# A block's own rows, times beta: four transposes of scaled rows instead of four matmuls with diag(beta)

## The edit

The tile that ScalarE prepares for block b is now `beta * h` (the four chunks of the block's own rows, each row scaled by its beta) instead of diag(beta), and TensorE adds it into the sums as four fp32 transposes against the identity. Block 0 keeps its matmuls with the diagonal.

```diff
             def add_own_rows(b):
 
                 if b >= 2:
                     pe.wait_ge(msg_ready, b - 1)
-                pe.wait_ge(diagonal_ready, b + 1)
+                pe.wait_ge(own_rows_ready, b + 1)
                 pe.wait_ge(h_ready, group_of(b * QUAD) + 1)
                 for a in range(QUAD):
-                    mm = pe.matmul(sub(agg_ps[:, b % 2, :], a), msg[:, b * QUAD + a, :], diagonal[:, a, :], start=a == 0,
-                                   stop=False)
-                mm.then_inc(diagonal_used, 1)
+                    if b == 0:
+                        mm = pe.matmul(sub(agg_ps[:, 0, :], a), msg[:, a, :], own_rows[:, a, :], start=a == 0,
+                                       stop=False)
+                    else:
+                        mm = pe.matmul(sub(agg_ps[:, b % 2, :], a), own_rows[:, a, :], ident[:, :], start=a == 0,
+                                       stop=False, is_transpose=True)
+                mm.then_inc(own_rows_used, 1)
...
-            def set_diagonal(b):
+            def set_own_rows(b):
 
                 if b:
-                    act.wait_ge(diagonal_used, b)
+                    act.wait_ge(own_rows_used, b)
+                    act.wait_ge(h_ready, group_of(b * QUAD) + 1)
                 for a in range(QUAD):
                     c = b * QUAD + a
-                    scale_op = act.activation(diagonal[:, a, :], ident[:, :], ACT.Identity, scale=cols_sb[:, c:c + 1])
-                scale_op.then_inc(diagonal_ready, 1)
+                    source = msg[:, c, :] if b else ident[:, :]
+                    scale_op = act.activation(own_rows[:, a, :], source, ACT.Identity, scale=cols_sb[:, c:c + 1])
+                scale_op.then_inc(own_rows_ready, 1)
```

More of the change, by code:

```diff
@@ L79 @@
 DVE_OWN = 15
-ACT_DIAGONAL = 8
+ACT_OWN_ROWS = 8
 ACT_LOAD = (3, 5)
@@ L159, in gnn_kernel @@
         ident = sb("ident", [P, P])
-        diagonal = sb("diagonal", [P, QUAD, P])
+        own_rows = sb("own_rows", [P, QUAD, P])
         ones = sb("ones", [P, 1])
@@ L214, in gnn_kernel @@
         g_lo_ready = sem("g_lo_ready")
-        diagonal_ready = sem("diagonal_ready")
-        diagonal_used = sem("diagonal_used")
+        own_rows_ready = sem("own_rows_ready")
+        own_rows_used = sem("own_rows_used")
         degrees_summed = sem("degrees_summed")
@@ L459, in neighbour_sums, with add_own_rows @@
                 mm.then_inc(native_used if native(b, k) else split_used, 1)
-            def add_diagonal(b):
+            def add_own_rows(b):
                 if b >= 2:
                     pe.wait_ge(msg_ready, b - 1)
-                pe.wait_ge(diagonal_ready, b + 1)
+                pe.wait_ge(own_rows_ready, b + 1)
                 pe.wait_ge(h_ready, group_of(b * QUAD) + 1)
                 for a in range(QUAD):
-                    mm = pe.matmul(sub(agg_ps[:, b % 2, :], a), msg[:, b * QUAD + a, :], diagonal[:, a, :], start=a == 0,
-                                   stop=False)
-                mm.then_inc(diagonal_used, 1)
+                    if b == 0:
[5 more added lines that the diff above has]
+                mm.then_inc(own_rows_used, 1)
             def project(e):
@@ L606, in _ @@
                     if k == 0:
-                        add_diagonal(b)
+                        add_own_rows(b)
                     neighbour_sums(b, k)
@@ L780, in _ @@
             act.wait_ge(ident_ready, 1)
-            set_diagonal(0)
+            set_own_rows(0)
             for g in range(GROUPS):
@@ L793, in _ @@
                     adj_hi(b, k)
-                    if k == ACT_DIAGONAL and b < LAST:
-                        set_diagonal(b + 1)
+                    if k == ACT_OWN_ROWS and b < LAST:
+                        set_own_rows(b + 1)
                     for e, place in epilogues(b, k):
```

## The program it belongs to

```python
h = relu(layernorm(x))                       # x: 4096 x 128, adj: 4096 x 4096
inv_deg = 1.0 / (sum(adj, axis=1) + beta)
agg = adj @ h + beta[:, None] * h            # <- beta times a block's own rows
x = x + inv_deg[:, None] * agg @ kernel + bias

h = relu(layernorm(x))
messages = h @ W_msg + b_msg
gates = sigmoid(messages @ W_q @ (messages @ W_k).T / sqrt(128) + gate_bias) * adj * adj
out = x + layernorm(relu(concat(h, gates @ messages) @ W_upd + b_upd)) * gamma + beta_ln
```

## The kernel as it stood

| What | Before |
|---|---|
| Time, median of 3 runs | 309.03 us (306.4 to 309.9) |
| Profiled execution, span of its slowest core | 305.7 us |
| TensorE (PE) busy | 288.3 us, 94%, 1183 instructions |
| VectorE busy | 259.2 us, 85% |
| GpSimd (POOL) busy | 228.9 us, 75% |
| ScalarE (ACT) busy | 189.6 us, 62% |
| The chain that ended last, by engine | PE 60%, DMA 21%, VectorE 6%, GpSimd 4% |
| Wait of TensorE for DMA of adj, in all | 5.2 us |
| ScalarE, one 128x128 tile of `diagonal` (line 686) | 388 ns |

### Profiler output for the unedited kernel

The page is one execution under the profiler, slowest core; times in us unless marked ns, Lnnn a source line. Parts: engine busy times, 40 slices in busy tenths (PEclk is TensorE's granted clock), DMA queues, the critical chain, the costliest instruction groups (busy, mean ns, idle before and its releaser), DMA issues.

```text
span 305.7 us, 3868 instructions; the slowest of 8 cores (301.8 to 305.7 us)
## 1 busy us (share of the span) xinstructions
PE 288.3 (94%) x1183; PEld 199.2 (65%) x1183; DVE 259.2 (85%) x375; ACT 189.6 (62%) x293; POOL 228.9 (75%) x149
## 2 busy tenths in 40 slices
PE   7689799979999999999999999999999999999991
PEld 7343355646877658766887668765887678866541
DVE  3478977999999995999999997999899989994734
ACT  4555614566576646867499736784597746943740
POOL 3466893999995667978889969979899969950302
PEclk9999799999999999999999999999999999999997
DMA  6999999998689879999799969999899989940001
GB/s 130 328 369 279 343 330 341 317 339 280 225 271 284 272 185 244 193 366 301 184 323 289 346 219 226 285 369 323 250 176 357 340 270 233 311 202 0 0 0 34
DMA packets 18165, 77.46 MB, mean 253 GB/s; under 512 B 2145, under 2 KB 2401, under 8 KB 14946
## 3 DMA queue, kind: packets, MB, share of 16 engines
q1 hardware_dynamic: 16560, 71.97, 74.9%
q10 hardware_dynamic: 1586, 5.26, 7.3%
HBM read 76.96 MB, written 0.26 MB: 253 GB/s over the span
## 4 chain that ended last, share of the span: by engine, by line
PE 60%; DMA 21%; DVE 6%; POOL 4%; ACT 3%; SPq 3%; issue 2%; POOLq 0%; DVEq 0%; ACTq 0%
DMA adj<-in_adj_t 21%; PE agg_ps L450 10%; PE agg_ps L437 9%; PE agg_ps L433 9%; PE agg_ps L434 9%; PE gate_agg_ps L541 8%; POOL tile_lo L1094 3%; DVE deg_ps L889 2%; PE scr L496 2%; PE scr L484 2%; PE logit_ps L433 2%; PE logit_ps L437 2%; PE logit_ps L434 2%; PE agg_ps L468 1%; SPq L390 1%
## 5 line engine op out<-in xcount | busy, mean ns | idle before, releaser
L1094 POOL TENSOR_TENSOR tile_lo<-adj,tile_hi 128x1024 fp32r<-128x1024 f32 x69 | 179.2, 2621 | 30.4 <-ACT tile_hi L678 30.4
L889 DVE TENSOR_TENSOR deg_ps<-deg_ps,adj 128x1024 f32<-128x1024 f32 x112 | 137.4, 1227 | 10.0 <-DMA adj<-in_adj_t 3.0
L678 ACT ACTIVATE tile_hi<-adj 128x1024 fp32r<-128x1024 f32 x89 | 92.8, 1055 | 39.9 <-DMA adj<-in_adj_t 20.5
L433 PE MATMUL agg_ps<-tile_hi,h_hi 128*128 128x512 f32 x178 | 74.9, 421 | 0.0
L450 PE MATMUL agg_ps<-adj,msg 128*128 128x512 f32 x148 | 68.6, 604 | 5.2 <-DMA adj<-in_adj_t 5.2
L437 PE MATMUL agg_ps<-tile_lo,h_hi 128*128 128x512 f32 x178 | 70.0, 393 | 1.6 <-DVE tile_lo L903 1.6
L434 PE MATMUL agg_ps<-tile_hi,h_lo 128*128 128x512 f32 x178 | 69.4, 390 | 0.0
L450 PEld LDWEIGHTS agg_ps<-adj,msg 128*128 128x128 f32 x148 | 27.8, 194 | 36.3 <-issue 28.4
L903 DVE TENSOR_TENSOR tile_lo<-adj,tile_hi 128x1024 fp32r<-128x1024 f32 x20 | 39.3, 1966 | 0.8 <-ACT tile_hi L678 0.8
L437 PEld LDWEIGHTS agg_ps<-tile_lo,h_hi 128*128 128x128 f32 x178 | 33.4, 188 | 10.1 <-DVE tile_lo L903 2.1
L434 PEld LDWEIGHTS agg_ps<-tile_hi,h_lo 128*128 128x128 f32 x178 | 33.5, 188 | 8.6 <-issue 2.4
(11 more groups left out here) (127 smaller groups left out, 340.4 us busy)
## 6 DMA issues: line engine op xcount, KB each, us to landing
adj<-in_adj_t SPq DMA_DIRECT2D x80, 512.0 KB, 12.3
adj<-in_adj_t SPq DMA_DIRECT2D x25, 1024.0 KB, 10.7
gate_adj<-in_adj_t ACTq DMA_DIRECT2D x10, 512.0 KB, 10.1
x<-in_x SPq DMA_DIRECT2D x3, 512.0 KB, 13.9
gate_adj<-in_adj_t SPq DMA_DIRECT2D x2, 512.0 KB, 8.1
x<-in_x SPq DMA_DIRECT2D x2, 256.0 KB, 3.9
w_sb<-in_weights SPq DMA_DIRECT2D x1, 384.0 KB, 15.3
out<-node_a SPq DMA_DIRECT2D x2, 128.0 KB, 1.7
```

The source lines that it names most:

```text
L433: pe.matmul(dst, w_hi, m_hi, start=start, stop=False)
L678: act.activation(tile_hi[:, tile_slot(unit), :, :], adj_unit(b, k), ACT.Copy).then_inc(hi_ready, 1)
L889: dve.tensor_tensor(deg_ps[:, :, :], deg_ps[:, :, :], here, ALU.add).then_inc(deg_added, 1)
L1094: pool.tensor_tensor(tile_lo[:, s, :, :], adj_unit(b, k), tile_hi[:, s, :, :].bitcast(F32), ALU.subtract).then_inc(lo_pool_ready, 1)
```

## Expected

TensorE, busy almost without a gap, was taken to bound most of the span, with adj transfers setting the pace in one middle stretch. Gains of 1.35 and 0.45 us sum to 1.8 us: 309.03 - 1.8 = 307.2 us, range 304.8 to 309.6 us.

## Timing with the edit

Change in run time: -0.53%.

| | Before | After |
|---|---|---|
| Time, median of 20 runs each | 308.0 us | 306.65 us |
| Ratio, with its 95% interval | | 0.9947 (0.9928 to 0.9965) |
| Profiled execution, span of its slowest core | 305.7 us (core 1) | 304.5 us (core 4) |
| TensorE busy, instructions | 288.3 us, 1183 | 287.4 us, 1155 |
| VectorE busy | 84.8% (259.2 us) | 84.5% (257.2 us) |

The kernel is 0.5% faster: 1.6 us by the ratio, 1.35 us by the two medians. The interval leaves no doubt that something was gained. The most that the shorter pieces could bring is 7 x 0.45 = 3.15 us, so half of it or a little more is not in the time.

The account below looks back on a forecast made before the run.

Parts of the forecast that it names:

- the prediction's mechanism: Head of each 512-node block on TensorE: fp32 products with diag(beta), two instructions each, become one-instruction transposes, 28 for 28.
- The price, 0.45 us a block: On the chain, a block's four products take 0.89 us and four transposes 0.44 us, so each block gains 0.45 us.
- the largest possible gain of 3.15 us: 0.45 us gained in each of seven blocks, 3.15 us at the very most; block 0 keeps its products.
- the gain is below 1% even if all of it is kept: Whole kernel, all seven blocks keeping their gain: chances 0.15 faster by over 1%, 0.77 within 1%, 0.08 slower by over 1%.
- a nearly full stream of adj transfers: Ahead of the chain's transfers, TensorE frees tiles 0.9 us sooner, but the stream can return that little; half counted, 0.45 us.
- the three products behind its last long transfer: Products at 179.71, 213.60 and 246.79 us, behind the chain's adj transfers, keep their whole gain: 3 x 0.45 = 1.35 us.
- the two ahead of it: Product at 112.22 us and that of block 2, ahead of the adj transfers, keep half their 0.9 us: 0.45 us.
- The prediction's case for a slower kernel: TensorE runs ahead of adj tiles, gains turn idle, shifted transfers add a microsecond: about 310 us; slower by over 1%, 0.08.

## Review

### Why the prediction was right, and where not

The main cause of the measured 0.5%: TensorE, which between 85 and 255 us had 0.17 us of gaps in the mean of the eight cores, runs one instruction instead of two for each of 28 tiles. The piece at the head of a block takes 0.44 us instead of 0.89 us, and with the scaled rows and the identity kept but the tiles multiplied as plain matmuls, the gain was gone (ratio 1.0024, interval 0.9997 to 1.005). This was the prediction's mechanism. The price, 0.45 us a block, was read before from the transposes of the same size in the epilogue, and it was right: an undisturbed step from block to block went from 33.18 to about 32.75 us.

The Trainium skill states in "FP8 and Floating Point Precision", section "TensorE Precision Notes", that a true fp32 product makes four passes through the array. This trace agrees for wide matmuls: an fp32 product of 512 columns takes 0.86 us, and an fp32r product of 512 columns steps on every 0.23 us, a ratio of 3.7, though the fp32 product shows as two instructions. The transpose is at half of the fp32 product of 128 columns, 0.11 against 0.22 us.

That about half of the largest possible gain of 3.15 us would come through was right too: the prediction said 1.8 us, and 1.6 us came by the ratio, 1.35 us by the medians. The time forecast, 307.2 us, started from three runs at 309.03 us, where 20 runs of the kernel before gave 308.0 us. It also said that the gain is below 1% even if all of it is kept; 3.15 us of 309.03 are 1.02%, just above.

The reason that it gave for the lost half, a nearly full stream of adj transfers that TensorE catches up with, is borne out in the main, though the size of its part is not settled. In the mean of the eight cores ScalarE's wait for adj, between 85 and 255 us, grew from 4.5 to 10.9 us, TensorE's gaps there from 0.17 to 0.82 us, and the DMA share from 0.900 to 0.938. With a quarter of each adj load of blocks 3 to 7 left away, five steps from block to block kept 1.88 us of a possible 2.17 us in the mean of the cores, where with full loads they kept 0.95 of 2.15 us, and TensorE's gaps in the changed kernel fell from 1.57 to 0.33 us. The whole kernel then gained 2.5 us from the change instead of 1.1 us on the same chip, but with the noise of these runs that difference may be chance.

The step that failed is where the gain is kept. The prediction read one chain of waits: the three products behind its last long transfer keep all, 3 x 0.45 = 1.35 us, and the two ahead of it half, 0.45 us. With transposes in blocks 5 to 7 alone, the time did not move (ratio 1.0002, interval 0.998 to 1.0023, where 1.35 us would be 0.9956). In the mean over runs and cores these late blocks brought 0.79 us, 58% of their saving (interval 0.5 to 1.1 us), and transposes in blocks 1 to 4 alone brought 0.88 us, 49% of theirs (0.5 to 1.3 us). The sum also counted only two blocks ahead of the transfer and put the other two at nothing, without a reason. So that the sum came out near was in part luck: late blocks keep less than it gave them, and the four early ones together, by this mean, more than its 0.45 us (by the time of the slowest core, ratio 0.9982 with an interval of 0.995 to 1.0013, the early ones can't be told from it). The chain was that of one core in one execution. On the slowest core after the change the long transfer stood at 180 us instead of 147 us, and in the kernel with late transposes at 192 us. A late transfer can fall in different blocks, and the time is that of the slowest of eight cores. Counting the chain's pieces behind a link as safe has no ground when the link moves.

The prediction's case for a slower kernel, each block's gain turning into idle time and a microsecond lost in a shifted order of the transfers, came true in part: what five steps from block to block took beyond the least of the cores grew from 0.50 to 1.70 us in the mean of the cores, against 2.15 us saved. It did not reach the full saving, and nothing was lost beyond it.

What stays open: the runs show that lighter transfers of adj let more of the saving through, but not whether the limit is the rate of the queues, the eight cores reading at once, or the time at which ring places come free. Making the loads lighter eases all three. VectorE has a part that is not explained: with the own rows left out altogether, 1.06 us of TensorE's 2.09 us of gaps ended with a product of VectorE, and in the changed kernel 0.14 us of 0.82 us. And 0.33 us of gaps that light loads left were not traced further.

### What to carry to other kernels

A product with a diagonal, in fp32, can be made a scaling on an engine with time to spare (ScalarE was 62% busy) and a transpose that adds into PSUM, at half of TensorE's time. Price it by what it takes from the bounding engine, and then ask how much slack the next supplier has: here leaving the whole piece out, 6.2 us of TensorE, lowered the mean of the cores by 2.12 us, where halving it, measured on another chip, lowered it by 1.85 us. The second half of such a saving was worth far less than the first.

A long transfer on the chain of one core is a sample, not a place. Compare the chains and waits of all cores before calling any block safe, and split a small effect by the mean over the cores and by the least step from block to block, which are quieter than the slowest core.

### What the runs showed of the hardware that was not expected

The slowest of eight cores responds unevenly to work on the bounding engine: 6.2 us more of TensorE (the products run twice) raised the mean of the cores by 4.39 us but the time by only 2.9 us (3.5 us by the medians), as the slowest core's distance above the mean shrank from 3.0 to 1.8 us, while the transposes, on the same chip, lowered the mean by 1.85 us and widened that distance to 3.7 us. Loading a quarter less of adj in blocks 3 to 7, with the matmuls in place, shrank it to 1.9 us.

The fp32 transposes step every 0.11 us although each has a duration of 272 ns in the trace: four of them fill 0.44 us of the chain. The Trainium skill gives, in "TensorE: Matmul & The Clock Gate", "Part 4: PE-mode transpose", about 275 ns for a 128x128 bf16 transpose within a kernel. The duration here, of fp32 ones, is the same, but back to back they overlap, and the step is what a sum has to use. The granted clock stayed 1.00, which is 2.4 GHz, from 85 to 255 us with and without them.
